# Expert activations kept in their PSUM bank until they are converted and split

**Profiler page.** How to read it: one execution, slowest core, us unless ns; L and a number is a source line. 1 busy time by engine, 2 the same in 40 slices (tenths; PEclk the granted TensorE clock), 3 DMA queues, 4 the chain that set the end, 5 groups by cost and what they waited for, 6 DMA issues and landing times.

```text
span 84.8 us, 1285 instructions
## 1 busy us (share of the span) xinstructions
PE 74.7 (88%) x361; PEld 57.1 (67%) x362; DVE 71.6 (84%) x203; ACT 53.3 (63%) x114; POOL 34.5 (41%) x35
## 2 busy tenths in 40 slices
PE   4979999987990088999999999999999999999970
PEld 1315658975430057998888888888878888878960
DVE  1879987799999998471999999999999999991580
ACT  6027689547930241299699796998886969981000
POOL 5007262058039960000029277005990955258000
PEclk9999999999999655559999999999999999999999
DMA  0768699999300000000029920000000000000004
GB/s 2 207 177 254 96 284 357 333 332 331 95 0 0 0 0 0 4 0 0 8 100 332 335 106 4 0 0 0 0 0 0 0 0 0 0 0 8 0 0 124
DMA packets 9234, 7.40 MB, mean 87 GB/s; under 512 B 696, under 2 KB 7308, under 8 KB 9228
## 3 DMA queue, kind: packets, MB, share of 16 engines
q1 hardware_dynamic: 9228, 7.32, 28.4%
HBM read 7.04 MB, written 0.28 MB: 86 GB/s over the span
## 4 chain that ended last, share of the span: by engine, by line
PE 68%; DVE 22%; DMA 3%; issue 3%; SPq 1%; DVEq 0%
PE bank L955 18%; PE bank L956 17%; PE bank L959 17%; PE bank L824 5%; PE bank L1011 4%; PE bank L862 4%; DMA xs<-in_x_dram 3%; DVE rstd L468 3%; PE bank L885 2%; DVE qn L623 2%; DVE var_eps L587 1%; DVE shift L591 1%; DVE x L556 1%; DVE quad_b L456 1%; DVE meanvar L573 1%
## 5 line engine op out<-in xcount | busy, mean ns | idle before, releaser
L760 DVE TENSOR_TENSOR hidl<-probs,hidh 128x512 fp32r<-128x512 f32 x28 | 26.7, 995 | 0.1
L400 ACT ACTIVATE probs<-bank,const_cols 128x512 f32<-128x512 f32 x32 | 21.7, 691 | 4.0 <-DVE hidl L760 2.9
L266 POOL TENSOR_TENSOR w1l<-w1s,w1h 128x512 fp32r<-128x512 f32 x8 | 11.0, 1371 | 17.0 <-DVE w1h L473 17.0
L407 ACT CAST hidh<-probs 128x512 fp32r<-128x512 f32 x26 | 16.1, 618 | 0.9 <-PE bank L959 0.7
L955 PE MATMUL bank<-n2h,w1h 128*128 128x512 f32 (+1 forms) x36 | 14.7, 408 | 0.0
L956 PE MATMUL bank<-n2h,w1l 128*128 128x512 f32 (+1 forms) x36 | 14.2, 394 | 0.0
L959 PE MATMUL bank<-n2l,w1h 128*128 128x512 f32 (+1 forms) x36 | 14.0, 390 | 0.0
L292 POOL TENSOR_TENSOR pT<-pT 128x512 f32<-128x512 f32 x5 | 8.6, 1715 | 12.5 <-DVE pT L771 12.4
L820 PE MATMUL bank<-zeros 128*128 128x512 bf16 x34 | 10.2, 456 | 1.2 <-DVE zeros L479 1.2
L955 PE MATMUL bank<-hidh,w2h 128*128 128x512 f32 x28 | 11.0, 394 | 0.0
L956 PE MATMUL bank<-hidh,w2l 128*128 128x512 f32 x28 | 11.0, 393 | 0.0
(11 more groups left out here) (121 smaller groups left out, 117.6 us busy)
## 6 DMA issues: line engine op xcount, KB each, us to landing
w1s<-in_L_ffn_w_dram SPq DMA_DIRECT2D x8, 256.0 KB, 6.2
w2s<-in_L_ffn_w_dram SPq DMA_DIRECT2D x8, 256.0 KB, 6.1
weight_all<-weight_rows SPq DMA_DIRECT2D x7, 256.0 KB, 5.0
kv<-in_ctx_dram SPq DMA_DIRECT2D x2, 256.0 KB, 3.4
xs<-in_x_dram SPq DMA_DIRECT2D x2, 128.0 KB, 2.5
out_dram<-result SPq DMA_DIRECT2D x2, 128.0 KB, 1.8
mixw<-in_L_ffn_mix_w_dram SPq DMA_DIRECT2D x1, 64.0 KB, 2.4
mixb<-in_L_ffn_mix_b_dram SPq DMA_DIRECT2D x1, 64.0 KB, 3.8
```

Source lines behind the costliest of these rows:

```text
L266: nc.gpsimd.tensor_tensor(w1l[:, e], w1s[:, e], w1h[:, e].bitcast(F32), ALU.subtract).then_inc(w1l_ready, 1)
L400: nc.scalar.activation(hid[:, n % H_BUFS], chunk_ps(n)[:], ACT.Silu, bias=const_cols[:, n:n + 1]).then_inc(hid_ready, 1)
L407: nc.scalar.copy(hidh[:, n % H_BUFS], hid[:, n % H_BUFS]).then_inc(hidh_ready, 1)
L760: nc.vector.tensor_tensor(hidl[:, n % H_BUFS], hid[:, n % H_BUFS], hidh[:, n % H_BUFS].bitcast(F32), ALU.subtract).then_inc(hidl_ready, 1)
```

**Timings so far.**

| what | us |
|---|---|
| time, median of 3 executions | 86.46 (85.69 to 86.84) |
| span of the profiled execution, first to last instruction (its own time is not among the three) | 84.8 |
| TensorE matmuls busy (L955, L956, L959 are the three matmuls of `three_passes`) | 74.7, 88% of the span |
| VectorE busy | 71.6, 84% |
| ScalarE busy | 53.3, 63% |
| GpSimd busy | 34.5, 41% |
| chain of waits that ended last, by engine | PE 68%, DVE 22%, DMA 3%, issue 3% |

**Task.**

```python
# x: 2 x 256 x 128, so 512 tokens with D = 128; E = 8 experts, F = 512
n = layer_norm(x, g2, be2)
flat = n.reshape(-1, D)
probs = jax.nn.softmax(flat @ router_w, axis=-1)
topw, topi = jax.lax.top_k(probs, TOP_K)
combine = jnp.sum(jax.nn.one_hot(topi, E) * topw[..., None], axis=1)
h = jax.nn.silu(jnp.einsum('td,edf->tef', flat, w1) + b1)
y = jnp.einsum('tef,efd->ted', h, w2) + b2
out = jnp.einsum('te,ted->td', combine, y)
return res + out.reshape(B, S, D)
```

**Modification.** For all chunks but the last expert's, `silu` writes the activated values back into the bank that it reads, and the conversion and the split read them there. `silu(n)` no longer waits for a free buffer of `hid`. `hidden(n)` waits for `hidl_ready` of four chunks earlier (the split) instead of `hid_ready` (the activation). The last expert's chunks go to `hid` as before; FC and H_BUFS are both 4.

```diff
--- before.py
+++ after.py
@@ -207,6 +207,10 @@
 
             return more_hid_ps.get(n, hid_ps[n % H_BANKS])
 
+        def activated(n):
+
+            return chunk_ps(n)[:] if n < LAST else hid[:, n % FC]
+
         def pair(b):
 
             return slice(b * TB, (b + 1) * TB)
@@ -394,17 +398,14 @@
 
             def silu(n):
                 act.wait_ge(hid_mm, n + 1)
-
-                if n >= H_BUFS:
-                    act.wait_ge(hidl_ready, n - H_BUFS + 1)
-                nc.scalar.activation(hid[:, n % H_BUFS], chunk_ps(n)[:], ACT.Silu,
+                nc.scalar.activation(activated(n), chunk_ps(n)[:], ACT.Silu,
                                      bias=const_cols[:, n:n + 1]).then_inc(hid_ready, 1)
 
             def high_part(n):
                 act.wait_ge(hid_ready, n + 1)
                 if n >= H_BUFS:
                     act.wait_ge(hid_used, n - H_BUFS + 1)
-                nc.scalar.copy(hidh[:, n % H_BUFS], hid[:, n % H_BUFS]).then_inc(hidh_ready, 1)
+                nc.scalar.copy(hidh[:, n % H_BUFS], activated(n)).then_inc(hidh_ready, 1)
 
             for n in range(NCH):
                 silu(n)
@@ -751,13 +752,13 @@
 
                 if n < DVE_HIGH:
                     dve.wait_ge(hid_ready, n + 1)
-                    nc.vector.tensor_copy(hidh[:, n], hid[:, n]).then_inc(first_hidh_ready, 1)
+                    nc.vector.tensor_copy(hidh[:, n], activated(n)).then_inc(first_hidh_ready, 1)
                     dve.wait_ge(first_hidh_ready, n + 1)
                 else:
                     dve.wait_ge(hidh_ready, n - DVE_HIGH + 1)
                 if n >= H_BUFS:
                     dve.wait_ge(hid_used, n - H_BUFS + 1)
-                nc.vector.tensor_tensor(hidl[:, n % H_BUFS], hid[:, n % H_BUFS], hidh[:, n % H_BUFS].bitcast(F32),
+                nc.vector.tensor_tensor(hidl[:, n % H_BUFS], activated(n), hidh[:, n % H_BUFS].bitcast(F32),
                                         ALU.subtract).then_inc(hidl_ready, 1)
 
             def weigh(e):
@@ -978,7 +979,7 @@
 
                     pe.wait_ge(gate_ready, T)
                 else:
-                    pe.wait_ge(hid_ready, n - H_BANKS + 1)
+                    pe.wait_ge(hidl_ready, n - H_BANKS + 1)
                 if n % FC == 0:
                     pe.wait_ge(w1l_ready, e + 1)
                 three_passes(chunk_ps(n)[:], w1h[:, e, w], w1l[:, e, w], n2h[:], n2l[:], True,
@@ -1008,7 +1009,7 @@
                     pe.wait_ge(y_part_ready, E - 2)
                 for i in range(T):
                     for n in chunks:
-                        last = nc.tensor.matmul(last_y_ps[i][:, 0:D], hid[:, n % H_BUFS, i * P:(i + 1) * P],
+                        last = nc.tensor.matmul(last_y_ps[i][:, 0:D], hid[:, n % FC, i * P:(i + 1) * P],
                                                 w2s[:, E - 1, n - LAST], start=(n == LAST), stop=(n == NCH - 1))
                     if chunks[-1] == NCH - 1:
                         last.then_inc(last_y_ready, 1)
```

**Forecast.** The prediction took TensorE to bound the kernel where the change acts. It summed 86.46 + 2.7 (start) + 3.9 (steady state) - 0.1 (gain) to about 93.0 us, range 90.0 to 95.8.

**Effect.** The edit cost 9.9% of the run time.

The changed kernel takes 95.09 us (median of 4 executions, 93.77 to 95.37) where the kernel before takes 86.65 beside it: ratio 1.0994, 95% interval 1.0878 to 1.111. It is slower. The execution in its profile took 93.77 us, the fastest of the four, with a span of 92.0 us; the traces therefore show 92.0 - 84.8 = 7.2 us of the loss.

What follows compares the result with a forecast made beforehand.

Steps and rivals of the forecast that it cites:

- TensorE bounds the expert stage, and the split moves onto its path: Where the change acts: hidden and project alternate without a gap, 1.39 us per pair; hidden(n+4) now needs the split of chunk n.
- A wait at the start: At hidden(7), which must wait for the fourth split, ending near 44.6: about 2.7 us of idle TensorE, not returned later.
- A loop of 3.1 us for two chunks: Steady state: conversion waits for project(n-4), so hidden(n+4) starts 3.1 us after hidden(n+2), against 2.77; 3.9 us over some 23 chunks.
- VectorE's other work between splits: On VectorE in steady state: other operations between splits may add a few tenths of a us.
- Quicker splits gain next to nothing: Splits with one PSUM operand stay near 0.74 us instead of 0.995, but TensorE did not wait for them; 0.3 us at most.
- the 0.1 counted for the tail: At the kernel's end: quicker splits were given 0.3 us at most, and the sum subtracts 0.1 us.
- splits still stretched by GpSimd: High-side case on VectorE: splits remain lengthened by GpSimd, giving 96 us or more; no separate chance given.
- a lower TensorE clock after the start's wait: High-side case on TensorE: its clock drops after the wait at the start, giving 96 us or more; no separate chance given.

**Why the prediction was right.**

The main cause, shown by undoing it: the refill of a bank now waits for the split of its previous chunk, and that made two waits binding on TensorE, the engine that had no gap before. With six buffers for the two parts and with the first four chunks left in SBUF, the kernel with its values in PSUM took 86.70 us, 1.005 times the time before; with neither it took 95.09.

- *TensorE bounds the expert stage, and the split moves onto its path.* Right. Before, hidden starts came every 1.39 us without a gap, and a split was needed by the projection six chunks later, and by the activation four chunks later, which waited 2.9 us for it in all without holding TensorE up. With the moved wait alone added to the kernel before, values still in SBUF, it took 98.87 us, 1.147 times the time before.
- *A wait at the start, forecast at 2.7 us.* Right in kind, 2.3 in size: the stretch from hidden(4) to hidden(7) grew from 2.91 to 5.22 us. The conversions from PSUM took 0.67 to 0.68 us each, near the 0.7 assumed, but the splits took 0.69 where 0.74 had been taken from the weighing operation, and three in a row took 1.89. The fourth split ended at 43.87 instead of 44.6; 0.23 us of that is an earlier start of the first conversion, 39.95 instead of 40.18. Leaving chunks 0 to 3 in SBUF took this wait away to the last 0.01 us.
- *A loop of 3.1 us for two chunks, because the conversion still waits for the projection that frees its buffer.* Right: 3.11 us measured from hidden(17) to hidden(19), in the order projection, conversion, split, refill. That the figure fits so well is in part luck: the conversion started 1.74 us after hidden(17) instead of 1.64, and shorter steps behind it (0.59 and 0.69 us for conversion and split instead of 0.62 and 0.74) made up for it. Over 24 chunks that is about 4.0 of the 5.07 us between hidden(7) and hidden(31), where 3.9 had been forecast. With six buffers instead of four this stretch was only 0.39 us longer than before. That the buffers of the next stage, and not the banks, closed the loop was thus right too.
- *VectorE's other work between splits: a few tenths, not counted in the sum.* This term was too small. In one place a weight conversion (0.76 us) and a bias operation (1.37 us beside GpSimd, 0.34 without) pushed one split 1.2 us behind its conversion, and TensorE lost 1.1 us there: 2.57 us from one `hidden` to the next instead of the usual 1.5. With no slack left in the loop, a delay of VectorE becomes one of the kernel.
- *Quicker splits gain next to nothing.* Right: they fell from a mean of 995 to 690 ns, below the 0.74 us forecast, and took 7.6 us of work off VectorE, yet the kernel with both waits undone was no faster than before. From hidden(31) to the end of the span it took 84.8 - 75.15 = 9.65 us before and 92.0 - 82.27 = 9.73 after, so not even the 0.1 counted for the tail came. (The 0.69 us that the prediction gives to a split beside an idle GpSimd does not stand in the rows that it names; the trace before has a median of 681 ns.)
- *Reasons to end higher: splits still stretched by GpSimd, or a lower TensorE clock after the start's wait.* The first did not occur: the longest split took 692 ns. In the trace the second did not either, as the granted clock was 1.00 from 40 to 80 us.

The sum gave 93.0 us, a loss of 6.5. The profiled execution took 93.77, and the median of all is 95.09, a loss of 8.4. The terms above account for the trace: 2.3 + 4.0 + 1.1 - 0.25 (an earlier start of hidden(4)) + 0.1 at the tail, about 7.2 us. The start put 0.4 us too high offsets part of the delay put too low.

The other three executions took 1.3 to 1.6 us longer than the profiled one. Their mean granted clock was 0.925 to 0.927, against 0.944. As an estimate from these means and the spans, with 1.2 GHz as half of full speed, TensorE ran at that level for 2 x (1 - 0.926) x 93.3 = 13.8 us in them, against 10.3 in the profiled one. The kernel before shows the same link: of its 13 executions beside the experiments, the seven at a mean of 0.940 had a median of 86.94 us, the six at about 0.960 one of 86.02. So a lower clock is the likely reason for the longer executions, and the sum counted nothing for it. Where in the run it fell, and whether the start's wait brought it about, stays open.

**What to carry to other kernels.**

When a buffer is released later, find every wait that the later release passes through, and add up the loop from refill to refill; if that loop holds a second resource with few buffers (here the four buffers of the rounded parts), its wait counts in the loop as well. Compare the loop with the pace of the bounding engine times the number of turns it covers, 3.11 against 2.77 us here, and do the first turns by themselves, since in them the releasing engine starts with a backlog. Here the operation made quicker off the bounding engine gained nothing, while the wait that came with it cost TensorE time.

**What the runs showed of the hardware.**

The split with one operand in PSUM never lengthened beside GpSimd; with both in SBUF it did. The tile view of `hidl` (minimum, median and maximum ns), first of the changed kernel, then of the kernel before with the wait alone added, then of the kernel before:

```profile
L761 DVE TENSOR_TENSOR hidl<-bank,hidh x28: 678/692/692, 40.7 to 81.5; 128x512 fp32r<-128x512 f32 x28
```

```profile
L760 DVE TENSOR_TENSOR hidl<-probs,hidh x28: 679/693/1780, 40.8 to 86.3; 128x512 fp32r<-128x512 f32 x28
```

```profile
L760 DVE TENSOR_TENSOR hidl<-probs,hidh x28: 676/681/1789, 40.6 to 74.9; 128x512 fp32r<-128x512 f32 x28
```

The medians lie within 12 ns of each other; only the maximum differs, 692 against 1780 and 1789. The gain of a PSUM operand here is thus not a quicker instruction but one that does not wait for GpSimd. GpSimd gained as well: its sums of two experts (L292 before, L296 after) fell from a mean of 1715 to about 1304 ns.

The Trainium skill, "SBUF — State Buffer", section "SBUF: two separate sides", says that VectorE and GpSimd share one pair of SBUF ports as an exclusive lock: of a VectorE operation with two SBUF inputs and a GpSimd operation that reads SBUF, the one that starts first has the pair for its whole length, and the other waits. The traces agree: with one input moved to PSUM the maximum of the split falls from 1780 to 692 ns, and the bias operation, whose inputs are still in SBUF, still reaches 1.37 us, from 63.14 to 64.51, behind a GpSimd operation that ends at 64.37.
